# Kernel of four attention and expert layers on eight cores: up weights in one ring with low halves in place; second attention rearranged

**Profiler page.** The page is one execution under the profiler, slowest core; times in us unless marked ns, Lnnn a source line. Parts: engine busy times, 40 slices in busy tenths (PEclk is TensorE's granted clock), DMA queues, the critical chain, the costliest instruction groups (busy, mean ns, idle before and its releaser), DMA issues.

```text
span 176.1 us, 3035 instructions; the slowest of 8 cores (170.2 to 176.1 us)
## 1 busy us (share of the span) xinstructions
PE 164.0 (93%) x1112; PEld 132.2 (75%) x1112; DVE 109.2 (62%) x288; ACT 88.0 (50%) x162; POOL 22.4 (13%) x31
## 2 busy tenths in 40 slices
PE   6999999998989999898499997999999998999994
PEld 6764656786768899687387886888889976788892
DVE  4459356456989565951378579977755644765810
ACT  6306223489546397526555279268537562023510
POOL 2602131201097001000001100000000013110000
PEclk9999999999999999999969999999999999999999
DMA  6899982499106500079976720899799671000000
GB/s 115 219 318 289 275 331 69 160 279 259 56 0 238 182 4 0 0 241 267 320 223 234 261 100 2 271 361 378 234 327 343 234 232 68 4 0 0 0 4 30
DMA packets 9574, 30.50 MB, mean 173 GB/s; under 512 B 1484, under 2 KB 3543, under 8 KB 8024
## 3 DMA queue, kind: packets, MB, share of 16 engines
q1 hardware_dynamic: 9414, 30.30, 54.3%
q10 hardware_dynamic: 146, 0.01, 0.1%
HBM read 30.17 MB, written 0.13 MB: 172 GB/s over the span
## 4 chain that ended last, share of the span: by engine, by line
PE 77%; DVE 11%; DMA 5%; issue 3%; ACT 2%; POOL 0%; SPq 0%; DVEq 0%; ACTq 0%
PE ps L615 20%; PE ps L631 16%; PE ps L529 6%; PE ps L458 5%; PE ps L481 4%; PE ps L493 4%; DMA down_ring<-w_in 4%; DVE wup_l L1197 4%; PE ps L623 3%; PE ps L733 3%; PE ps L715 3%; PE ps L678 2%; PE ps L465 2%; PE ps L512 2%; DMA x<-x_in 1%
## 5 line engine op out<-in xcount | busy, mean ns | idle before, releaser
L631 PE MATMUL ps<-down_ring,ht 128*128 128x256 f32 (+1 forms) x138 | 34.3, 390 | 0.5 <-DMA down_ring<-w_in 0.5
L831 ACT ACTIVATE wup_h<-up_ring 128x1024 fp32r<-128x1024 f32 (+5 forms) x36 | 30.1, 889 | 9.0 <-DMA up_ring<-w_in 9.0
L1197 DVE TENSOR_TENSOR wup_l<-up_ring,wup_h 128x1024 fp32r<-128x1024 f32 (+4 forms) x32 | 31.3, 1009 | 0.0
L615 PE MATMUL ps<-wup_h,xt_h 128*128 128x512 f32 (+5 forms) x72 | 27.3, 385 | 2.0 <-DVE wup_l L1197 2.0
L631 PEld LDWEIGHTS ps<-down_ring,ht 128*128 128x128 f32 (+1 forms) x138 | 25.2, 194 | 4.0 <-issue 1.2
L615 PE MATMUL ps<-wup_l,xt_h 128*128 128x512 f32 (+5 forms) x72 | 25.2, 356 | 0.0
L913 ACT ACTIVATE s_act<-ps,rstd 128x512 f32<-128x512 f32 (+5 forms) x18 | 10.8, 602 | 20.2 <-PE ps L615 19.9
L615 PE MATMUL ps<-wup_h,xt_l 128*128 128x512 f32 (+5 forms) x72 | 19.7, 355 | 0.0
L458 PE MATMUL ps<-spare 128*128 128x128 f32 x106 | 17.4, 306 | 1.1 <-DVE spare L1393 1.1
L458 PEld LDWEIGHTS ps<-spare 128*128 128x128 f32 x106 | 16.0, 219 | 2.8 <-issue 1.4
L414 POOL TENSOR_TENSOR rstd<-var_eps,mhalf 128x1 f32<-128x1 f32 x8 | 4.4, 550 | 107.9 <-DVE var_eps L1056 107.9
(11 more groups left out here) (197 smaller groups left out, 231.1 us busy)
## 6 DMA issues: line engine op xcount, KB each, us to landing
up_ring<-w_in SPq DMA_DIRECT2D x11, 1024.0 KB, 6.8
down_ring<-w_in SPq DMA_DIRECT2D x12, 512.0 KB, 6.1
down_ring<-w_in SPq DMA_DIRECT2D x4, 384.0 KB, 7.0
up_ring<-w_in SPq DMA_DIRECT2D x2, 768.0 KB, 6.3
ct<-ctx_t SPq DMA_DIRECT2D x2, 512.0 KB, 6.7
cn<-ctx_n SPq DMA_DIRECT2D x1, 1024.0 KB, 12.1
up_ring<-w_in SPq DMA_DIRECT2D x2, 512.0 KB, 8.0
rest_w<-rest_in SPq DMA_DIRECT2D x1, 1024.0 KB, 15.3
```

The costliest lines, as they stand in the source:

```text
L615: last = pe.matmul(dst, src[:, k, :], half[:, a:a + group.width], start=p == 0, stop=p == len(parts) - 1)
L631: last = pe.matmul(ps[:, Y_BANK, 0:D], ht[0:size, g % 2, a:a + P], down_ring[0:size, slot, c * D:(c + 1) * D], start=first and c == 0, sto ...
L831: return act.activation(dst, src, ACT.Copy)
L1197: last = dve.tensor_tensor(wup_l[g % 2][:, c], up_ring[:, g % UP_SLOTS, c], wup_h[g % HIGH_SLOTS][:, c].bitcast(F32), ALU.subtract)
```

**Starting point.**

| | before |
|---|---|
| time, median of 3 runs | 177.36 us (177.33 to 178.43) |
| the profiled execution's own time | 178.0 us |
| its span, core 0 (the slowest) | 176.1 us |
| spans of cores 0 to 7 | 176.1, 170.6, 170.2, 173.5, 174.4, 171.1, 175.7, 170.4 us |
| TensorE busy, core 0 | 164.0 us (93%) |
| VectorE, ScalarE, GpSimd busy | 109.2 (62%), 88.0 (50%), 22.4 us (13%) |
| share of the chain that ended last | PE 77%, DVE 11%, DMA 5%, issue 3%, ACT 2% |

**Reference program.**

```python
def _L1_xattn_ref(x, context, Wq, Wk, Wv):      # 32 heads of 8
    def _rmsnorm(t):
        return t * jax.lax.rsqrt(jnp.mean(t * t, axis=-1, keepdims=True) + EPS)
    ...
    q = _rmsnorm(q)
    k = _rmsnorm(k)
    scale = HEAD_DIM ** (-0.5)
    scores = jnp.einsum('bhnd,bhmd->bhnm', q, k) * scale
    attn = jax.nn.softmax(scores, axis=-1)
    out = jnp.einsum('bhnm,bhmd->bhnd', attn, v)
    return out.transpose(0, 2, 1, 3).reshape(b, n, NHEADS * HEAD_DIM)

def _moe_forward(hidden_states, gate_w, w1, w3, w2, sw1, sw3, sw2):   # L1; L2 and L3 are alike
    ...
    h = jnp.einsum('th,ehi->eti', x, w1)
    g = jnp.einsum('th,ehi->eti', x, w3)
    y_all = jnp.einsum('eti,eih->eth', jax.nn.silu(h) * g, w2)
    ...
    shared = jax.nn.silu(x @ sw1) * (x @ sw3) @ sw2
    return (y + shared).reshape(hidden_states.shape)

def _L3_xattn_ref(x, k, v, Wh, wg_w, wo_w, gn_gamma, gn_beta):
    ...
    V = jnp.einsum('bshd,hde->bshe', vh, Wh)     # v3 in the kernel
    ...
    O = jnp.einsum('hst,bthe->bshe', A, V).reshape(b, s, dim)
    ...

x = x + _L1_xattn_ref(_layernorm(x, axis=-1), ctx_2048, L1_xattn_Wq, L1_xattn_Wk, L1_xattn_Wv)
x = x + _L1_ffn_ref(_layernorm(x, axis=-1), ...)
x = x + _L2_xattn_ref(_layernorm(x, axis=-1), ctx_2048, mask_BxS2_bk0)
x = x + _L2_ffn_ref(_layernorm(x, axis=-1), ...)
```

**Change tried.** The three up slots and the two low buffers become one ring of 12,800 columns, in which a group takes only the columns that it needs; the low half is written over the weights themselves. The high halves get a ring of 8,192 columns. A load waits for the up matmuls of the last group that it overlaps, and is issued in another order. Rounding and subtraction are done one group earlier, and GpSimd subtracts for three groups. In the second attention the reciprocal roots of key and query norms are one ScalarE function instead of a square root and a VectorE reciprocal, the key norms are finished before the query norms, all mixings come before the output turns, the moments of the first half of x are taken before the second half is there, and only four of the eight v3 projections stay; the other four stand in the third attention in place of four warming steps.

```diff
-POOL_SPLIT = [BASE[1], BASE[1] + 1]
-UP_SLOTS, DOWN_SLOTS = 3, 4
-HIGH_SLOTS = 3
+POOL_SPLIT = [BASE[1], BASE[1] + 1, BASE[1] + 2]
+UP_SEMS, DOWN_SLOTS = 8, 4
...
+RING, HIGHS = 12800, 8192
...
+def places(sizes, room):
+    spans, at = [], 0
+    for n in sizes:
+        at = 0 if at + n > room else at
+        spans.append((at, at + n))
+        at += n
+    over = [max([j for j in range(i) if spans[j][0] < b and spans[j][1] > a], default=None) for i, (a, b) in enumerate(spans)]
+    return spans, over
+RING_SPANS, RING_OVER = places([g.down_at for g in GROUPS], RING)
+HIGH_SPANS, HIGH_OVER = places([g.down_at for g in GROUPS[SPLIT0:]], HIGHS)
...
+LATER_LOADS = sorted([(RING_OVER[g], 0, g) for g in range(11, len(GROUPS))] + [(g - DOWN_SLOTS + 2, 1, g) for g in range(8, len(GROUPS))])
...
+        with nc.sbuf_tensor("up_ring", [P, RING], F32) as up_ring:
             pass
-        wup_l1 = sb("wup_l1", [P, UPW], F32R)
-        with nc.sbuf_tensor("kt", [P, K, T], F32) as kt:
-            pass
-        wup_h = [sb(f"wup_h{i}", [P, UPW], F32R) for i in range(HIGH_SLOTS)]
-        wup_l = [sb("wup_l0", [P, UPW], F32R), wup_l1]
+        low_ring = sb("low_ring", [P, RING], F32R)
...
+        high_ring = sb("high_ring", [P, HIGHS], F32R)
...
+        def low_halves(g, a, b):
+            first = RING_SPANS[g][0]
+            return low_ring[:, first + a:first + b]
...
             def load_up(g):
-                n, last = GROUPS[g].down_at, g - UP_SLOTS
-                if 0 <= last < SPLIT0:
-                    sp.wait_ge(up_ps, last + 1)
-                elif last in POOL_SPLIT:
-                    sp.wait_ge(wup_rest, pool_lows(last))
-                elif last >= SPLIT0:
-                    sp.wait_ge(wup_lo, lows(last))
-                sp.dma_start(up_ring[:, g % UP_SLOTS, 0:n], w_in[g][:, 0:n]).then_inc(up_loaded[g % UP_SLOTS], 16)
+                n, (a, b) = GROUPS[g].down_at, RING_SPANS[g]
+                if RING_OVER[g] is not None:
+                    sp.wait_ge(up_ps, RING_OVER[g] + 1)
+                if b > EARLY_AT:
+                    sp.wait_ge(y_ps, 1)
+                if b > EARLY_AT + 2 * K * D:
+                    sp.wait_ge(z_ready, SPLIT0)
+                if b > KV_AT:
+                    sp.wait_ge(vals_ps, 2)
+                if b > KV_AT + 2 * K * D:
+                    sp.wait_ge(sk_ready, 2 * len(UNITS) if b > RING - B * HEADS1 else 1)
+                sp.dma_start(weights(g, 0, n), w_in[g][:, 0:n]).then_inc(loaded(g)[0], 16)
...
             sp.dma_start(b2[:, :], b2_in).then_inc(ld_b2, 16)
             load_up(2)
             load_down(1)
+            load_up(3)
             load_down(2)
+            load_up(4)
             sp.dma_start(rest_w[:, 0:GATE_AT[0]], rest_in[:, 0:GATE_AT[0]]).then_inc(ld_rest, 16)
             sp.dma_start(headmask[:, :], headmask_in).then_inc(ld_headmask, 16)
...
             sp.dma_start(masku[:, :], mask_in).then_inc(ld_mask, 16)
             sp.dma_start(dec[:, :], decay_in).then_inc(ld_dec, 16)
...
-            for g in range(5, len(GROUPS)):
-                load_up(g)
-                load_down(g - 2)
-            load_down(len(GROUPS) - 2)
-            load_down(len(GROUPS) - 1)
+            load_up(6)
+            load_up(7)
+            load_down(4)
+            load_down(5)
+            load_up(8)
+            load_down(6)
+            load_down(7)
+            load_up(10)
+            load_up(9)
+            for _, second, g in LATER_LOADS:
+                if second:
+                    load_down(g)
+                else:
+                    load_up(g)
...
                     if u >= 2:
                         mix(u - 2)
-                    if u == LAST_UNIT:
-                        output_turn(0, 0)
-                        output_turn(0, 1)
-                    if u == LAST_UNIT + 1:
-                        pe.wait_ge(sk_ready, 2 * LAST_UNIT)
-                        for b in range(2):
-                            values3(b)
+                for c in range(K):
+                    for r in range(2):
+                        output_turn(c, r)
                 pe.wait_ge(sk_ready, 2 * LAST_UNIT + 2)
-                for b in range(4, 6):
-                    values3(b)
-                output_turn(1, 0)
-                output_turn(1, 1)
-                for b in (2, 3, 6, 7):
+                for b in range(4):
                     values3(b)
 
...
-                stay_busy(WARM_SCORES)
+                for b in range(4, B):
+                    values3(b)
...
-            def high_up(g):
-                half, n = up_parts(g)
-                act.wait_ge(up_loaded[g % UP_SLOTS], 16 * (g // UP_SLOTS + 1))
-                if g - HIGH_SLOTS >= SPLIT0:
-                    act.wait_ge(up_ps, g - HIGH_SLOTS + 1)
-                for c in (slice(0, half), slice(half, n)):
-                    copy(wup_h[g % HIGH_SLOTS][:, c], up_ring[:, g % UP_SLOTS, c]).then_inc(wup_hi, 1)
...
+            def high_up(g, parts=(0, 1)):
+                act.wait_ge(*loaded(g))
+                if HIGH_OVER[g - SPLIT0] is not None:
+                    act.wait_ge(up_ps, SPLIT0 + HIGH_OVER[g - SPLIT0] + 1)
+                elif HIGH_SPANS[g - SPLIT0][1] > KF_AT:
+                    act.wait_ge(kt_ps, B // 2)
+                    act.wait_ge(ksq_ready, len(TASKS))
+                for a, b in [halves_of(g)[p] for p in parts]:
+                    copy(highs(g, a, b), weights(g, a, b)).then_inc(wup_hi, 1)
...
-                    if n and i < count - 1 and g0 + i + 3 < len(GROUPS):
-                        high_up(g0 + i + 3)
-                if n and g0 + count + 2 < len(GROUPS):
-                    high_up(g0 + count + 2)
+                    if n and i < count - 1 and g0 + i + 4 < len(GROUPS):
+                        high_up(g0 + i + 4)
+                if n and g0 + count + 3 < len(GROUPS):
+                    high_up(g0 + count + 3)
...
-            act.activation(q_r[:, :], qss[:, :], ACT.Sqrt, bias=rms_eps[:, :], scale=1.0 / HD1).then_inc(qrs_ready, 1)
+            act.activation(q_y[:, :], qss[:, :], ACT.Abs_reciprocal_sqrt, bias=rms_eps[:, :], scale=1.0 / HD1).then_inc(qrs_ready, 1)
...
+                if u in (1, 3):
+                    high_up(BASE[1] + 2, parts=[u // 2])
...
-            values3(0)
-            values3(1)
             table(ACT.Silu)
-            high_up(BASE[1] + 2)
+            high_up(BASE[1] + 3)
...
+            values3(2)
+            values3(3)
...
+                if block == 3:
+                    after(dve.bn_stats(stat[:, 6:12], src[:, P:D]))
+                    after(dve.bn_aggr(mv[:, :], stat[:, :]))
+                else:
+                    moments(src)
...
             def low_up(g, parts=(0, 1)):
-                half, n = up_parts(g)
-                if g - 2 >= SPLIT0:
-                    dve.wait_ge(up_ps, g - 1)
                 for p in parts:
-                    c = (slice(0, half), slice(half, n))[p]
                     dve.wait_ge(wup_hi, 2 * (g - SPLIT0) + 1 + p)
-                    last = dve.tensor_tensor(wup_l[g % 2][:, c], up_ring[:, g % UP_SLOTS, c], wup_h[g % HIGH_SLOTS][:, c].bitcast(F32),
-                                             ALU.subtract)
+                    a, b = halves_of(g)[p]
+                    last = dve.tensor_tensor(low_halves(g, a, b), weights(g, a, b), highs(g, a, b).bitcast(F32), ALU.subtract)
...
                         hidden(n, g0 + i)
-                        if i + 2 < count:
-                            low_up(g0 + i + 2)
-                        elif g0 + count < len(GROUPS):
-                            low_up(g0 + count, parts=[i + 2 - count])
+                        if g0 + i + 3 < len(GROUPS):
+                            low_up(g0 + i + 3, parts=[0] if i + 1 == count else (0, 1))
...
-                reciprocal_roots(1)
-                dve.wait_ge(dve_step, steps[0])
-                squared = step(dve.tensor_tensor(k_a[:, :], k_y[:, :], k_y[:, :], ALU.mult))
+                dve.wait_ge(key_roots, 1)
+                after(dve.tensor_tensor(k_a[:, :], k_y[:, :], k_y[:, :], ALU.mult))
+                after(dve.tensor_tensor(k_b[:, :], k_a[:, :], k_h[:, :], ALU.mult))
+                normed = step(dve.scalar_tensor_tensor(k_y[:, :], k_b[:, :], 1.5, k_y[:, :], ALU.add, ALU.mult))
                 dve.wait_ge(qsq_ready, 1)
                 dve.tensor_reduce(qss[:, :], qsq[:, :].rearrange("p (n d) -> p n d", d=HD1), AX.X, ALU.add).then_inc(qss_ready, 1)
                 dve.wait_ge(qss_ready, 1)
-                step(dve.tensor_scalar(q_h[:, :], qss[:, :], -0.5 / HD1, -0.5 * RMS_EPS, ALU.mult, ALU.add))
-                dve.wait_ge(dve_step, squared)
-                step(dve.tensor_tensor(k_b[:, :], k_a[:, :], k_h[:, :], ALU.mult))
+                after(dve.tensor_scalar(q_h[:, :], qss[:, :], -0.5 / HD1, -0.5 * RMS_EPS, ALU.mult, ALU.add))
                 dve.wait_ge(qrs_ready, 1)
-                after(dve.reciprocal(q_y[:, :], q_r[:, :]))
```

(152 more changed lines are left out.)

33 lines of the change are left out of this document (15 added, 18 removed).

**Forecast.** The prediction took TensorE's in-order stream, busy 93% of the span, as the bound. Its terms, 2.7 + 1.1 + 2.0 + 0.4 + 1.6 - 0.7 = 7.1 us plus about 0.6, took 177.4 to 169.7 us, range 167.0 to 173.0.

**After the run.** Change in run time: -4.8%.

The changed kernel takes 168.95 us (median of 4 runs, 168.8 to 170.53) against 177.35 us before on the same chip: a ratio of 0.952, 95% interval 0.948 to 0.956, or 8.4 us less.

The account below looks back on a forecast made before the run.

Parts of the forecast that it names:

- Core 0 comes to the wait of core 2: End of second layer's experts: the in-place ring's earlier loads cut core 0's wait for the gated product by 2.7 us.
- slow matmuls: Behind core 0's wait: 1.1 us from six down matmuls, about 0.6 us from warming matmuls, slow at the lower clock.
- The three waits for low halves: Second or third group of each later layer: low halves made one group earlier should remove TensorE's waits, 2.0 us.
- the norm chain: Second attention: a shorter chain returns at most the 0.4 us that TensorE waits for the normed queries.
- v3 and the end: End of second attention: half of v3 leaves, 16 matmuls of 1.79 us; VectorE's chain then ends late, so 1.6 counted.
- The third attention takes 0.7 us back: Third attention: the 16 moved v3 matmuls replace eight warming ones of 1.09 us, costing 0.7 us more.
- The way to the other side: Second and third layers: late 1 MB loads stall ScalarE, GpSimd's third low half slows VectorE; about 180 us, chance 0.04.

**Why the prediction was right, and where its terms were off.**

The forecast was 169.7 us with a range of 167 to 173; the kernel takes 168.95. The main cause of the gain, and about half of it, is the lead of the weight loads. Before, the up ring had three slots, so the 1 MB loads of the third layer's first up weights were issued only 5.9 and 8.1 us after the second layer's experts had begun (at 73.3 and 75.5 us on core 0). They landed too late for ScalarE, whose rounding copies waited for them (2.89 and 2.15 us on core 0); the activation queued behind the copies was late, TensorE idled, and on the two worst cores it worked on at a lower granted clock. That stage took 19.0 us on the core where the second load landed after 6.5 us, and 23.7 where it took 10.1. A fourth slot alone brought the stage to 19.0 on all eight cores and the kernel down by 2.4% (interval 1.6 to 3.1), about half of the whole gain; holding only two loads back in the changed kernel spread the stage to 18.4 to 22.4 us again.

- *Core 0 comes to the wait of core 2: 2.7 us, with 1.1 and 0.6 us of slow matmuls behind it.* The mechanism held. The sum of 4.4 us was sized nearly right: with the fourth slot alone that stage fell by 4.75 us on core 0, and 0.2 more in the third attention, where its clock had still been low. Core 2, taken as the measure, was itself late: its stage took 19.73 us before and 18.98 with the fourth slot.
- The forecast read the slow matmuls off as a cost of the stall, and the traces show it: granted clock 0.61 right after TensorE had idled for 2.3 of 4.4 us, so part of the stretch at 1.2 GHz and the rest at 2.4; with two loads held back 0.57, and eight matmuls in 3.23 us instead of 1.73. The Trainium skill (*TensorE: Matmul & The Clock Gate*, "What's actually happening") says that recent activity of the array decides its clock between these two levels; the trace agrees.
- While core 0 stalled, its loads moved 325 GB/s with the DMA engines 92% busy, against at most 378 GB/s in any slice of that core: once the loads had begun late there was little speed left to catch up with. The Trainium skill (*DMA: Bandwidth & Descriptors*, "Bandwidth") puts a core's share at roughly 358 GB/s when both cores of a memory pair stream; the trace is near that, and its 378 lies above it.
- *The three waits for low halves (what rounding leaves of the weights), 2.0 us.* Under-sized. With rounding and subtraction one group later again the waits were 2.0 us, but the three expert stages took 0.95, 1.1 and 0.6 us more, 2.65 in all. A wait costs more than its idle time: the twelve matmuls behind one take 3.01 us in the chain instead of 2.77. Behind the first, single ones are no slower (0.39 to 0.40 us in either), so that is probably the overlap with the work ahead, lost at the wait; this was not tried.
- *The second attention, 0.4 us for the norm chain and 1.6 for v3 and the end.* Together under-sized, 2.0 against the 2.67 us by which the stage fell, and divided wrongly. Putting all of v3 (the values of the fourth attention) back cost it 1.4 us, a little less than the 1.6. Of the 1.3 that remained, the norm chain gave 0.57 (the stretch up to the first scores went from 7.48 to 6.91 us), more than the 0.4 that TensorE had waited for the query norms and that the forecast took as its most. The other 0.7 lie behind the first scores, with the mixings before the turns and the early moments, to which the forecast gave no gain of their own.
- *The third attention takes 0.7 us back.* It took 1.05 us. The moved matmuls took 1.98 us and not the 1.79 they took in their old place, so 0.9 in place of 0.7; and their copies, 0.99 us on ScalarE, were left out of the forecast: TensorE now waits 0.3 us for them ahead of the third layer's experts.
- *The way to the other side, loads that wait for whole matmuls and a slower VectorE.* It did not come. ScalarE still waits 6.8 us for up loads on core 4, but no such wait reaches TensorE; and the scaling of scores on VectorE (128x256) takes 0.41 to 0.43 us beside GpSimd's third subtraction, as it did before.

The stages of core 0 before and of core 4 after (profiled executions) add up: 4.75 us for the loads, 2.65 for low halves, 2.67 for the second attention, less about 0.85 in the third (1.05, with 0.2 of core 0's slow clock gone) and 0.15 in the first layer make 9.1 us, the difference of the two spans (176.1 to 167.0). The forecast summed to 7.7: nearly every gain was sized too small. It came within 0.75 us of the measured time partly by luck, for it read its terms on an execution of 178.0 us and took them from a median of 177.4, and it counted too little of what the third attention takes back.

What stayed open: how the 0.7 us behind the first scores divide between the order of mixings and the early moments; whether low halves could be made a group earlier without the rings; and why the same loads take longer on some cores. None of these was tried.

**What to carry to other kernels.**

Where one in-order engine both prepares later weights and serves the present step, a late load stalls the present step; compare the same wait on all cores, and the time from issue to landing of the loads behind it: here a spread between cores was a spread of the transfers. Give loads enough room to be issued ahead of the stage that computes beside them; here a fourth slot gave the expert stages as much as the ring sized by columns did without the earlier low halves. Prepare one group earlier where the profile shows the consumer waiting, and count more for such a wait than its idle time. When work is moved into another stage, count its copies there as well as its matmuls.

**What was not expected of the hardware.**

The time of the whole was set by the core with the slowest loads: with the same code, issued at the same point of the stage, one load took 6.5 us on core 1 and 10.1 on core 0 of one execution, and the second layer's experts 19.03 and 23.72 us. The first layer varies between cores too, and this was not cured: it ends between 40.9 and 42.0 us in the changed kernel, and between 39.9 and 43.2 in the one with its attentions put back. In the changed kernel the four cores that end it last (41.8 us and later) are the four whose granted clock stood at 0.5 for 6.8 us near the start; the others end it by 41.2. That is not the whole cause, as the core that ended it at 43.2 kept full clock.
